# Image loads of two convolutions: one queue or two, and the order of the partition groups

**Profile.** One profiled execution on the slowest core, in us unless ns is written; L12 is line 12 of the kernel. 1 busy time (PEld: TensorE's weight loads), 2 busy tenths in 40 slices (PEclk: granted clock), 3 DMA queues, 4 the chain that ended last, 5 costly groups with the idle time before them and its releaser, 6 DMA issues.

```text
span 1606.9 us, 21152 instructions; the slowest of 8 cores (1593.1 to 1606.9 us)
## 1 busy us (share of the span) xinstructions
PE 1335.8 (83%) x7320; PEld 984.9 (61%) x7320; DVE 842.3 (52%) x3106; ACT 694.8 (43%) x1950; POOL 182.6 (11%) x221
## 2 busy tenths in 40 slices
PE   0696985735799999492999999999999999999883
PEld 0232332333544433192899999999888888877772
DVE  4334212545644532221444555666677777777773
ACT  0111211407244122131555556666666656666663
POOL 0120110003411111000100000000000000000000
PEclk9997997776799999755999999999999999999996
DMA  9698896959754467599030030110300301202103
GB/s 196 158 263 230 195 314 169 267 110 195 153 132 126 112 176 202 102 195 166 1 53 1 1 53 1 27 28 1 53 1 1 53 1 19 35 1 34 20 1 52
DMA packets 250634, 156.62 MB, mean 97 GB/s; under 512 B 142272, under 2 KB 242176, under 8 KB 250496
## 3 DMA queue, kind: packets, MB, share of 16 engines
q1 hardware_dynamic: 238912, 120.67, 36.0%
q0 software_dynamic: 10368, 34.09, 7.8%
q10 hardware_dynamic: 1248, 0.52, 0.2%
HBM read 70.56 MB, written 50.59 MB: 75 GB/s over the span
## 4 chain that ended last, share of the span: by engine, by line
PE 30%; DVE 13%; ACT 7%; SPq 4%; issue 3%; DMA 1%; POOLq 0%; POOL 0%
PE sums_ls L1151 20%; PE sums_ls L1163 10%; DVE fc_ls L1248 5%; SPq L1094 4%; DVE ig_ls L1255 3%; ACT chunk_ls L1191 3%; DVE cell_ls L1261 3%; ACT gate_ls L1202 2%; DVE hid_ls L1271 2%; ACT chunk_ls L1194 1%; DMA img_ls<-x 1%; ACT tc_ls L1206 0%; DVE cell_ls L1281 0%; DVE hid_ls L1277 0%; SPq L1098 0%
## 5 line engine op out<-in xcount | busy, mean ns | idle before, releaser
L1151 PE MATMUL sums_ls<-img_ls,wx 128*128 128x128 f32 (+20 forms) x2784 | 614.8, 383 | 35.5 <-DMA img_ls<-x 35.5
L1151 PEld LDWEIGHTS sums_ls<-img_ls,wx 128*128 128x128 f32 (+1 forms) x2784 | 516.8, 213 | 69.0 <-issue 35.7
L1202 ACT ACTIVATE gate_ls<-sums_ls,bias 128x128 f32<-128x128 f32 (+24 forms) x976 | 259.2, 320 | 226.6 <-PE sums_ls L1163 220.6
L352 PE MATMUL cps_l<-xb_l,wf_l 128*64 128x512 f32 x744 | 342.3, 614 | 0.0
L1163 PE MATMUL sums_ls<-hid_ls,wh 128*128 128x128 f32 (+26 forms) x1952 | 294.7, 292 | 31.7 <-DVE hid_ls L1271 26.0
L1163 PEld LDWEIGHTS sums_ls<-hid_ls,wh 128*128 128x128 f32 x1952 | 270.7, 204 | 72.4 <-DVE hid_ls L1271 55.9
L1248 DVE SCALAR_TENSOR_TENSOR fc_ls<-gate_ls,cell_ls 64x128 f32<-64x128 f32 (+24 forms) x488 | 149.5, 306 | 296.0 <-ACT gate_ls L1202 290.5
L1271 DVE SCALAR_TENSOR_TENSOR hid_ls<-gate_ls,tc_ls 64x128 f32<-64x128 f32 (+24 forms) x976 | 217.7, 223 | 20.7 <-ACT tc_ls L1206 6.8
L500 ACT ACTIVATE oc_l<-cps_l,nb_l 128x512 f32<-128x512 f32 x128 | 86.4, 687 | 328.6 <-PE cps_l L352 236.9
L1206 ACT ACTIVATE tc_ls<-cell_ls 64x128 f32<-64x128 f32 (+24 forms) x488 | 128.1, 263 | 159.8 <-DVE cell_ls L1261 156.8
L350 PE MATMUL cps_l<-xa,wf_l 128*64 128x512 f32 x384 | 184.0, 628 | 10.0 <-ACT oc_l L500 6.7
(11 more groups left out here) (155 smaller groups left out, 645.9 us busy)
## 6 DMA issues: line engine op xcount, KB each, us to landing
x<-oc_l SPq DMA_DIRECT2D x252, 128.0 KB, 4.2
xb_l<-xa POOLq DMA_DIRECT2D x64, 258.0 KB, 4.9
xb_l<-xa_l POOLq DMA_DIRECT2D x64, 258.0 KB, 4.8
img_ls<-x SPq DMA_DIRECT2D x16, 1024.0 KB, 21.3
out_dram<-chunk_ls SPq DMA_DIRECT2D x32, 512.0 KB, 9.5
xa<-in_x_dram SPq DMA_DIRECT2D x32, 256.0 KB, 11.9
xa_l<-in_x_dram SPq DMA_DIRECT2D x32, 256.0 KB, 11.2
xa<-x SPq DMA_DIRECT2D x8, 1024.0 KB, 14.9
```

Of the source, the lines that this page charges most:

```text
L352: ins = nc.tensor.matmul(cps[2 * C:P, b], wf[u][:, dw], copy_b[:, :, dw:dw + W], **f)
L1151: nc.tensor.matmul(sums[:, c, t % 2, k, a - r0:b - r0], tile(wx[half], k)[used], x, start=a == r0, stop=turn + 1 < times)
L1202: nc.scalar.activation(gate[k][:, r0:r1], sums[:, c, t % 2, k, 0:r1 - r0], ACT.Tanh, bias=bias[:, k:k + 1]).then_inc(gates_ready[k][c], 1)
```

**Old kernel.**

- time, median of 3 runs: 1614.21 us (1613.03 to 1619.06)
- the profiled execution's own span, slowest core: 1606.9 us (cores from 1593.1 to 1606.9)
- TensorE busy: 1335.8 us, 83%
- VectorE busy: 842.3 us, 52%
- ScalarE busy: 694.8 us, 43%
- GpSimd busy: 182.6 us, 11%
- DMA of hardware queue q1: 238912 packets, 120.67 MB, 36.0% of 16 engines
- mean granted TensorE clock, this core: 0.910

**Task.**

```python
x = x + conv3x3(_gn(x), sign(weight)) / sqrt(C_IN * 9)             # layer 0
x = x + irfft2(einsum('bixy,ioxy->boxy', rfft2(_gn(x))[:16, :16], w1c))  # layer 1, 16 x 16 modes
v = _gn(x)                                                         # layer 2: a kernel per image and channel
x = x + depthwise_conv3x3(v, (relu(v.mean((2, 3)) @ w1 + b1) @ w2 + b2))
x = x + row_lstm(_gn(x), W1, W2, b1, b2)                           # layer 3: a scan of 256 steps
```

**Patch.** The DMAs of a chunk are issued in the order of partition groups 0, 2, 1, 3 instead of 0, 1, 2, 3, and so are the stores of the convolutions. Where a whole image is loaded (the first image of either convolution's block and both halves of the load in the spectral stage), the sync engine issues groups 0 and 1 and ScalarE's queue groups 2 and 3. In the first convolution ScalarE's four small set-up loads come after its first two chunks; in the second its 16 loads come ahead of the spectra copies. The loads of image 1 that stand between the stores stay with the sync engine.

```diff
--- before.py
+++ after.py
@@ -30,11 +30,13 @@
 
 
 N_CHUNK_LOADS = 16 * S
-
-
-def load_chunk(eng, src, n, to, loaded, j):
-
-    for s in range(S):
+ACROSS = (0, 2, 1, 3)
+LOWER, UPPER = (0, 1), (2, 3)
+
+
+def load_chunk(eng, src, n, to, loaded, j, parts=ACROSS):
+
+    for s in parts:
         rows = image(src, n).rearrange("b c (k s) w -> s (b c) k w", s=S)[s][:, CK * j:CK * (j + 1)]
         eng.dma_start(to[C * s:C * (s + 1), CK * j:CK * (j + 1), 1:W + 1], rows).then_inc(loaded[j], 16)
 
@@ -229,14 +231,14 @@
                 set_up(sp)
 
             for j in range(NCH):
-                load_chunk(sp, src, u0, xa[u0], xa_loaded[u0], j)
+                load_chunk(sp, src, u0, xa[u0], xa_loaded[u0], j, LOWER)
 
             def body(n, u, last, tail):
                 for h in range(HC):
 
                     sp.wait_ge(evac, n * NGI + 4 + 2 * (h + 1))
                     o = h % 4
-                    for s in range(S):
+                    for s in ACROSS:
                         blocks = HB - (h == HC - 1 and s == S - 1)
                         r0 = h * HB * S + 1 + s
                         rows = image(dst, n)[:, :, r0:r0 + (blocks - 1) * S + 1:S, 0:W]
@@ -469,8 +471,10 @@
                 act.wait_ge(var_ready, n + 1)
                 nc.scalar.activation(root[:], veps[:], ACT.Sqrt).then_inc(root_ready, 1)
 
-            if not second:
-                set_up(act)
+            for j in range(NCH):
+                load_chunk(act, src, u0, xa[u0], xa_loaded[u0], j, UPPER)
+                if not second and j == 1:
+                    set_up(act)
             act.sem_inc(evac, 4)
             if second:
                 for q in range(0, 8, 2):
@@ -771,7 +775,7 @@
                     load_plain(sp, src, 1, xh[nb % 2], nb, f, loaded[nb % 2])
 
             for j in range(NCH // 2):
-                load_chunk(sp, src, 0, xa0, xa0_loaded, j)
+                load_chunk(sp, src, 0, xa0, xa0_loaded, j, LOWER)
 
             sp.wait_ge(prod_act, 2)
             sp.wait_ge(prod_dve, 2)
@@ -890,7 +894,11 @@
             act.wait_ge(w_loaded, 16)
             copy(wm[group(2), shifted(2)], wm[group(0), shifted(0)]).then_inc(w_act, 1)
             evacuate(act, copy, 1, 0, col_act, turn_act)
+            for j in range(NCH // 2):
+                load_chunk(act, src, 0, xa0, xa0_loaded, j, UPPER)
             evacuate_products(act, copy, (0, 1), prod_act)
+            for j in range(NCH // 2, NCH):
+                load_chunk(act, src, 0, xa0, xa0_loaded, j, UPPER)
 
             for b in range(NB):
                 act.wait_ge(tt_low, 2 * b + 2)
```

**Forecast.** The prediction saw the change act where whole images are fetched, with the first image's load alone setting the pace at the start. Terms -9 - 4 - 3 + 12 = -4 us gave 1610 us, range 1597 to 1623.

**Effect.** Run time went up by 0.58%.

The changed kernel takes 1619.62 us (median of 8 runs, 1615.96 to 1626.73) against 1610.18 us of the kernel before (8 runs, 1608.23 to 1619.06): ratio 1.0058, 95% interval 1.0036 to 1.0080. It is slower by about 9 us. The profiled execution's slowest core spans 1616.3 us (cores from 1609.8 to 1616.3).

The account below looks back on a forecast made before the run.

Parts of the forecast that it names:

- the spectral stage: At its end, engines wait for SyncE's 16 loads; 8 issues end earlier but ScalarE's 8 slow product transfers: 3 us less.
- the start of the second convolution: ScalarE issues 16 loads ahead of the spectra copies that PE's inverse transforms hang on: about 14 us, 12 counted as delay.
- The first load: First image's load at the start: two queues on separate partition halves near 280 GB/s, 30 us instead of 40, 9 less.
- The reason given: First load: 32-partition pieces taken one after another from one queue seem held by their place in SBUF, at 208 GB/s.
- The order 0, 2, 1, 3 in the first convolution: While image 1 loads, neighbouring transfers overlap a little, easing ScalarE's waits for stores (27.3 us): 4 us less.
- strongest way to slower: Two queues only share 208 GB/s, first load gains nothing, ScalarE's 16 issues put 20 us ahead of the copies: 1630 us.

**Why the prediction was wrong.**

The time of 1619.62 us lies inside the range of 1597 to 1623, but on the other side of no change: 4 us less was forecast, 9 us more was measured. The forecast of 1610 us was reckoned from 1614.21 us, the median of 3 runs; over 8 runs the kernel before takes 1610.18 us, so that the time came inside the range says little. The outcome, slower by over 0.5%, had been given a chance of 0.22. Of the four terms of the sum two held and two failed: the spectral stage (3 us less forecast, 4.2 us more measured, off by 7.2) and the start of the second convolution (12 us more forecast, 16.7 measured, off by 4.7). Neither miss alone turns the gain into this loss: with the other term as forecast, the measured terms come to 2.1 us more or 0.4 us less.

**Main cause of the outcome.** At the start of the second convolution ScalarE first issues 16 image loads, and the copies of the spectra, on which TensorE's inverse transforms hang, begin 17.7 us after the stage instead of 1.0 us (medians of 8 cores). With only these loads given back to the sync engine's queue the kernel took 1599.79 us, 20 us less than the changed kernel's median and 0.9914 of the kernel before (0.9882 to 0.9945); with only this split put into the kernel before, it took 1634.87 us, 1.0151 of it (1.0104 to 1.0198). Without this one placement the change would have been a gain.

**The first load, forecast at 9 us less: right.** The rate rose from 203 to 213 GB/s to 299 and 272 GB/s in two stretches of the slowest core, and the square root of the first image's variance came 9.1 us earlier. With this split alone it came 10.0 us earlier, and the kernel took 0.9961 of before (0.9939 to 0.9982). The row behind the forecast, 299 GB/s for loads over all 128 partitions, was read a little loosely: its busy share is 0.97 and not the 1.11 of the first load, and from 306.80 us on pieces of 32 partitions are issued in that stretch too. The reason given, that a transfer of 32 partitions is held by its place in SBUF, is only partly shown: with the queues crossed, so that neighbouring transfers share a half, the cores moved 237 to 256 GB/s at first, between the 204 to 211 of one queue and the 295 to 311 of two queues on separate halves, and that root came at 43.0 us, between 51.0 and 40.9. How much is the place and how much the second queue isn't settled. The Trainium skill, "SBUF — State Buffer", section "Door 1: The DMA port swizzle", says that partitions 0 to 63 reach only eight of the sixteen ports and 64 to 127 the other eight; the lower rate of the crossed queues at first agrees with it in direction. The Trainium skill, "DMA: Bandwidth & Descriptors", section "Rules for kernel authors", says of transfers to disjoint halves of the partitions "Don't bother — they serialize", as both use all 16 engines; here two queues on disjoint halves moved 295 to 311 GB/s where one moved 204 to 211, so for pieces of 32 partitions the measurement decides against it.

**The order 0, 2, 1, 3 in the first convolution, forecast at 4 us less: right in size.** From the first image's root to the last bank the stage took 209.0 us before and 204.0 after; with the order alone 205.7. Nearly all of it lies ahead of the second image's root, while image 1 is being loaded: 103.6 us from root to root before, 98.6 after, 99.6 with the order alone, and 102.7 and 103.2 in the two kernels that keep the old order and split only the first load or only the second convolution's. ScalarE's waits for stores there sum to 39.2 us before, 34.7 after and 36.9 with the order alone. Whether the order of the loads or that of the stores does it isn't shown. With the order alone the whole kernel took 0.9961 of before (0.9933 to 0.9990), as it also speeds the first load (3.0 us).

**The spectral stage, forecast at 3 us less: wrong sign, the step with the largest miss.** It was foreseen that fewer issues by SyncE would end the barrier's wait sooner and that ScalarE's 8 loads would slow the small transfers of the products. But the slowing got no price of its own, and it is the larger of the two. VectorE's wait at the barrier fell from 5.30 to 1.90 us on the slowest cores, as hoped, but the products, from ScalarE's copy of them through store and reload to their use, took 23.7 us instead of 16.5. The stage grew by 4.2 us (107.8 to 112.0). With the second convolution's loads and the second half of these loads both given back to SyncE, the latter behind the products, they took 16.3 us and the stage 105.4; with only the second convolution's given back it was 24.0 and 111.4. The first of these kernels took 1595.83 us and the second 1599.79, but their intervals overlap.

**The second convolution's start, forecast at 12 us more: too small, the second miss.** The mechanism was right and the size was not. It was reckoned that 16 issues would take 14 us because ScalarE would have a queue of its own to fill first, and 2 us of that were written off as slack. The issues took 16.94 us on the slowest core (16.9 to 18.3 over the cores), and the delay of 16.7 us arrived whole: the copies came 6.8 us later than before and the variance root behind them 7.3 us, so there was no slack. In the kernel with this split alone the issues took 23.76 us. The nearest row, 39.77 us for 32 issues, gives 19.9 us for 16, between the two; halving it without corrections would have been the better estimate. The forecast's own strongest way to slower had these 20 us in it, but its other condition, that two queues only share the 208 GB/s, did not hold.

With the measured terms, -9.1 - 5.0 + 4.2 + 16.7 = +6.8 us where the copies begin, and +7.3 at the variance root. The profiled executions differ by 10.1 us at the last stores, but the scan itself hardly differs: from its start to the last stores six cores of the changed kernel take 918.4 to 922.5 us, and the eight of the kernel before 918.7 to 922.8. Only cores 0 and 1 take longer, 928.9 and 929.1 us. Their granted clock from 670 to 1590 us was 0.90, that of all others and of the kernel before 0.92 to 0.93; whether that makes the difference wasn't tried.

**What to carry to other kernels.**

An engine that issues DMAs is occupied by it, and the price depends on what is under way. ScalarE issued 8 loads of 256 KB in the spectral stage in 3.85 us, 0.48 us each, and 16 at the second convolution's start in 16.94 us, about 1.06 us each. There both queues issued 32 loads in 28.0 us, which is 300 GB/s for their 8.4 MB: by this estimate the issues went no faster than the transfers. So a second queue is free only on an engine that has nothing to do there: ScalarE at the start of this kernel, but not where the next stage hangs on its first instruction, and not just ahead of a small transfer on which others wait. Read for each place separately which engine is idle; here a split that gained 10 us in one stage lost 17 in another.

**What the runs showed of the hardware.**

- Loads in pieces of 32 partitions from one queue moved 203 to 213 GB/s with the DMA engines at a busy share of 1.10 to 1.13. With the same pieces from two queues, one for each half of the partitions, it was 295 to 311 GB/s at 1.09 to 1.10 (both queues, 10 to 20 us). So here the busy share did not tell what room was left.
- The order of the pieces in a single queue is worth a little: 217 to 242 GB/s in the order 0, 2, 1, 3, where the order 0, 1, 2, 3 moved 204 to 211 in the same stretch.
- The same 16 issues took ScalarE 16.9 to 18.3 us where image 0's loads had come from two queues and had all been issued some 9 us earlier, and 23.0 to 23.9 us where they had come from one and were issued up to the start of the stage.
- Small transfers suffer from another queue's bulk: from the first issue of the products' store (4 transfers of 64 KB) to that of their reload it took 3.5 us, and 8.9 to 11.0 us when 8 loads of 256 KB were issued from ScalarE's queue just ahead of and beside it. With those 8 loads moved behind the products it was 3.5 us again.
